# Four transformer blocks on eight cores: rings with rows 8 apart, one shift row per head, shared kv heads in block 1, paired value matmuls and a three-bank MLP

## What was changed

Eight things are changed together. (1) In the rings, a value's row stands at 8 times its number plus 0, 4 or 1, instead of in three solid runs of 16; peaks read 125 of the rows. (2) One shift row (127) per head: `k_ring` holds ones there, and each head's maxima go into its own head's row, with no copies for the other three. (3) The rows of neither kind are cleared by ten transfers out of a row of zeros in HBM, after block 0's attention, in place of the memset of `q_ring` and the per-block transfers of shift rows. (4) Block 1 projects, rounds, loads and stores 4 key and value heads and no copies. (5) The maxima of a group stand in columns of a 128-wide tile that is otherwise zero, and are turned by two transposes in place of matmuls with the identity. (6) Value matmuls of two key tiles are issued together. (7) The MLP has three banks for hidden tiles and a lag of three. (8) Some tiles move: block 1 and 2's first values to bank W[0], gates to W[0].

```diff
+APART = P // HD
+PART_AT = (0, 4, 1)
+RING_ROWS = (HD - 1) * APART + max(PART_AT) + 1
+SHIFT_ROW = P - 1
+SPARE_ROWS = [r for r in range(APART) if r not in PART_AT]
-LAGM = 2
+LAGM = 3
+MLP_RING = 3
...
+        def k_parts(l, part, c):
+            return (stage[0:P:P // KVW, 2 + part, 0, toks(c)] if l == 1 else stage[:, 2 + part, :, toks(c)]).bitcast(F32)
+        def ring_rows(ring, r):
+            return ring[PART_AT[r]:PART_AT[r] + (HD - 1) * APART + 1:APART]
+        def v_bank(l, c):
+            return OB if c else PK[2] if l == 0 else W[0]
+        def hid_bank(n):
+            return PK[(n - 1) % MLP_RING]
+        def kept_rows(gg):
+            return slice(Q4 * (gg % G), Q4 * (gg % G) + GH)
+        def max_of(gg):
+            return neg_max[:, gg % G, :, kept_rows(gg)]
...
             def load_k(l, c):
+                heads = KV if l == 1 else H
                 for r, part, ready in ((0, 0, "k_rounded"), (2, 0, "k_rounded"), (1, 1, "k_split")):
                     sp.wait_ge(S[ready], seq(l, c))
-                    sp.dma_start(k_ring[HD * r:HD * (r + 1), :, toks(c)].bitcast(F32), head_parts(2 + part, c)).then_inc(k_loaded[c], 16)
+                    sp.dma_start(ring_rows(k_ring, r)[:, 0:heads, toks(c)].bitcast(F32), k_parts(l, part, c)).then_inc(k_loaded[c], 16)
...
-                sp.dma_start(q_ring[SHIFT:SHIFT + GH, c, GH * g:GH * (g + 1), :].bitcast(F32),
-                             shift[SHIFT:SHIFT + GH, :].bitcast(F32).unsqueeze(1).broadcast_to([GH, GH, NC])).then_inc(S["shift_set"], 16)
+                sp.dma_start(q_ring[SHIFT_ROW:P, c, GH * g:GH * (g + 1), :].bitcast(F32),
+                             shift[kept_rows(gg), :].bitcast(F32)).then_inc(S["shift_set"], 16)
+            def clear_rings():
+                sp.wait_ge(S["ada_summed"], 2)
+                sp.wait_ge(S["rows_kept"], 16)
+                for ring in (q_ring, k_ring):
+                    for row in SPARE_ROWS:
+                        sp.dma_start(by_group(ring)[row:row + (HD - 1) * APART + 1:APART], row_of_all(ZEROS, HD, G)).then_inc(S["rings_cleared"], 16)
+                sp.wait_ge(S["rings_cleared"], 16 * 2 * len(SPARE_ROWS))
+                sp.dma_start(by_group(k_ring)[SHIFT_ROW:P], row_of_all(ONES, 1, G)).then_inc(S["ones_loaded"], 16)
...
-            pool.wait_ge(S["ada_summed"], 2)
-            nc.gpsimd.memset(q_ring[:].bitcast(F32), 0.0).then_inc(S["q_cleared"], 1)
...
-                project_part(K_BANK[c], D, c, "k_summed")
+                project_part(K_BANK[c], D, c, "k_summed", 1 if l == 1 else DT)
...
+                width = KVW if l == 1 else D
...
-                            last = mm(ps[:, V_BANK[c], D * i:D * (i + 1)], a[:, c, t, P * i:P * (i + 1)], w[:, t, 2 * D:3 * D],
+                            last = mm(ps[:, v_bank(l, c), D * i:D * i + width], a[:, c, t, P * i:P * (i + 1)], v_weights(l, w, t),
...
                 for qt in range(CT):
-                    last = mm(ps[SHIFT:SHIFT + GH, OB, NC + P * qt:NC + P * (qt + 1)], neg_max[:, gg, qt, :], ident[:], start=True, stop=True)
+                    last = turn(ps[:, OB, NC + P * qt:NC + P * (qt + 1)],
+                                neg_max[:, gg % G, qt, :], ident[:])
...
-                    if u >= 0 and u % 2 == 1:
+                    if u >= 0 and u % 4 == 3:
+                        values(l, u // GU, u % GU // 2 - 1)
                         values(l, u // GU, u % GU // 2)
...
-                if n > 2:
-                    pe.wait_ge(S["hid_split"], n - 2)
+                if n > MLP_RING:
+                    pe.wait_ge(S["hid_split"], n - MLP_RING)
...
                     if c == 1:
+                        if l == 0 and f == 0:
+                            dve.wait_ge(S["gates_ready"], 1)
+                            V.memset(neg_max[:], 0.0).then_inc(S["max_cleared"], 1)
```

More of the change, by code:

```diff
@@ L45 @@
 U = 2 * G * GU
+KV = 4
+KVW = KV * HD
 KR = 3 * HD
 SHIFT = 2 * Q4
+APART = P // HD
+PART_AT = (0, 4, 1)
+RING_ROWS = (HD - 1) * APART + max(PART_AT) + 1
+SHIFT_ROW = P - 1
+ONES_AT = P - KR
+ZEROS, ONES = range(2)
+SPARE_ROWS = [r for r in range(APART) if r not in PART_AT]
 MASK_BIG = 2.0 ** 100
@@ L129, in blocks_kernel @@
                   tscale, mask, sel, identity, out):
-    sel_scr = nc.dram_tensor("sel_rows", (P - KR + GH, GH * N), F32, kind="Internal").ap()
+    row_scr = nc.dram_tensor("zeros_ones", (2, GH * N), F32, kind="Internal").ap()
     mask_scr = nc.dram_tensor("mask_bias", (1, N), F32, kind="Internal").ap()
@@ L191, in blocks_kernel @@
         dist = sb_at(v0_at, "dist", [P, CT, N])
+        ada_rows = sb_at(v0_at, "ada_rows", [P, 2, N])
         z = sb("z", [P, NT, D])
@@ L195, in blocks_kernel @@
         h_lo = sb("h_lo", [P, 2, DT, NC], F32R)
-        q32 = sb("q32", [P, DT, NC])
+        v32_at = top[0]
         v32 = sb("v32", [P, CT, D])
+        low32 = sb_at(v32_at, "low32", [P, 2, NC])
         rows = sb("rows", [P, NROW, D])
@@ L219, in blocks_kernel @@
         neg_half = sb("neg_half", [P, NT])
-        neg_max = sb("neg_max", [P, 2 * G, CT, GH])
+        neg_max_at = top[0]
+        neg_max = sb("neg_max", [P, G, CT, P])
+        gain_rows = sb_at(neg_max_at, "gain_rows", [P, 3, D])
         neg_part = sb("neg_part", [P, 2, G, CT, GH])
@@ L275, in tiles, with q_parts @@
             return slice(CT * c, CT * (c + 1))
-        def head_parts(at, c):
-            return stage[:, at, :, toks(c)].bitcast(F32)
+        def q_parts(part, c):
+            return stage[:, part, :, toks(c)].bitcast(F32)
+        def k_parts(l, part, c):
+            return (stage[0:P:P // KVW, 2 + part, 0, toks(c)] if l == 1 else stage[:, 2 + part, :, toks(c)]).bitcast(F32)
+        def ring_rows(ring, r):
+            return ring[PART_AT[r]:PART_AT[r] + (HD - 1) * APART + 1:APART]
         def chunks(l):
@@ L285, in norm_bank, with k_head @@
             return W[0] if which != c and (l, which) != (0, 1) else W[1]
-        K_BANK, Q_BANK, V_BANK = TS, (OB, TS[0]), (PK[2], OB)
+        K_BANK, Q_BANK = TS, (OB, TS[0])
         MLP_BANK = TS
+        def v_bank(l, c):
[6 more added lines that the diff above has]
+            return neg_max[:, gg % G, :, kept_rows(gg)]
+        def k_head(l, i):
+            return i // GH if l == 1 else i
         def adds_row(l, which):
@@ L329, in _ @@
             sp.dma_start(mask_u8[:], mask).then_inc(S["ld_small"], 16)
-            sp.dma_start(sel_scr, sel).then_inc(S["sel_kept"], 16)
+            sp.dma_start(row_scr, sel[0:ONES_AT + 1:ONES_AT, :]).then_inc(S["rows_kept"], 16)
             def load_qkv(l):
@@ L358, in load_q @@
                     sp.wait_ge(S[ready], seq(l, c))
-                    sp.dma_start(q_ring[HD * r:HD * (r + 1), c, :, :].bitcast(F32), head_parts(part, c)).then_inc(q_loaded[c], 16)
+                    sp.dma_start(ring_rows(q_ring, r)[:, c, :, :].bitcast(F32), q_parts(part, c)).then_inc(q_loaded[c], 16)
             def spread_shift(l, gg):
@@ new lines, in by_group, with row_of_all @@
+            def by_group(ring):
+                flat = ring[:].bitcast(F32)
+                return flat.rearrange("p c (g j) n -> p (c g) (j n)", g=G // 2) if ring is q_ring else flat.rearrange("p (g j) n -> p g (j n)", g=G)
+            def row_of_all(row, rows, n):
+                return row_scr[row:row + 1, :].unsqueeze(1).broadcast_to([rows, n, GH * N])
+            def clear_rings():
[6 more added lines that the diff above has]
+                sp.dma_start(by_group(k_ring)[SHIFT_ROW:P], row_of_all(ONES, 1, G)).then_inc(S["ones_loaded"], 16)
@@ L371, in _ @@
             load_qkv(1)
+            clear_rings()
             for l in range(1, L):
                 if l == 1:
[L375 to L379, removed]
@@ L380, in _ @@
                     sp.wait_ge(S["mask_formed"], 1)
                     sp.dma_start(mask_scr, mask_row[:]).then_inc(S["mask_stored"], 16)
-                else:
+                if l == LAST:
                     sp.wait_ge(S["proj_done"], seq(l - 1, 1))
[L385 to L391, removed]
+                    sp.dma_start(by_group(q_ring)[SHIFT_ROW:P, 0:G // 2], row_of_all(ONES, 1, G // 2)).then_inc(S["ones_loaded"], 16)
@@ L613, in turn_normed, with project_part @@
                 last.then_inc(S["zt_ready"], 1)
-            def project_part(bank, at, c, done):
-                for i in range(DT):
+            def project_part(bank, at, c, done, parts=DT):
+                for i in range(parts):
                     for t in range(DT):
@@ L637, in project_q, with v_weights @@
                 project_part(Q_BANK[c], 0, c, "q_summed")
+            def v_weights(l, w, t):
+                w = w[:, t, 2 * D:3 * D]
+                return w.rearrange("p (k r) -> p k r", k=KV)[:, :, 0:HD] if l == 1 else w
             def project_v(l, c):
@@ L701, in attention0 @@
                 pe.wait_ge(S["o0_ready"], 2)
-                conditioning(ADA_REST, ada_rest, P * ADA_TILES[0], (OB, PK[2]))
```

(68 more changed lines are left out.)

19 lines of the change are left out of this document (7 added, 12 removed).

## What the kernel has to compute

```python
# block 0: one head of width 256
h = film(rmsnorm(x, norm1_w), cond, film1_w, film1_b)
x = x + softmax(Q @ K.T * D**-0.5) @ V @ proj_w + proj_b
# block 1: 16 query heads of 16, but only 4 key/value heads (HKV = 4, REP = 4)
h = _ln(x) * (1 + sc1) + sh1
k = (h @ wk.T).reshape(b, n, HKV, HD);  v = (h @ wv.T).reshape(b, n, HKV, HD)
scores = einsum('bqgrh,bkgh->bgrqk', q, k) / sqrt(HD)
x = x + g1 * (einsum('bgrqk,bkgh->bqgrh', softmax(scores), v).reshape(b, n, d) @ wo.T)
# block 2: 16 heads of 16; block 3: 16 heads of 16, with a distance term and a mask
scores = einsum('bhqd,bhkd->bhqk', q, k) / sqrt(hd) - torus_dist * torus_scale
# every block, after its attention
x = x + gate * (gelu(norm(x) @ w1 + b1) @ w2 + b2)
```

## Where the time went without the edit

| | |
|---|---|
| median time of 3 runs | 459.77 us (459.07 to 460.8) |
| span of the profiled execution | 458.7 us (slowest core; the others 452.9 to 455.4) |
| TensorE busy | 395.0 us (86%), mean granted clock 0.959 |
| VectorE / ScalarE / GpSimd busy | 274.5 / 217.4 / 156.0 us |
| TensorE in 150 to 175 us (block 1's attention) | busy 25.00 of 25.00 us, clock 1.00 |
| TensorE in 110 to 120 us | busy 8.65 us, granted clock 0.83 |
| TensorE in 225 to 250 us | busy 19.09 us |
| gap ahead of a values batch | from 163.30 to 163.63 us (scores before it start, it starts); from 163.06 to 163.30 between other groups |
| starts of two projection matmuls (L621), full clock | 106.07, 106.19 us |
| the gates' wait (L605 on L1291) | 5.0 us, once |
| q_ring memset on GpSimd | starts 61.93 us, lasts 6.92 us |
| gate rows done on GpSimd | 80.9 us |
| spare rows of k_ring by transfer | 2560 KB |
| k_ring and q_ring loads | 256 KB each, 6.4 and 10.8 us to landing; DMA at 104 to 133 GB/s from 95 to 112 us |

### One profiled run, no edit

How to read it: one execution, slowest core, us unless ns; L and a number is a source line. 1 busy time by engine, 2 the same in 40 slices (tenths; PEclk the granted TensorE clock), 3 DMA queues, 4 the chain that set the end, 5 groups by cost and what they waited for, 6 DMA issues and landing times. The chain is left out here.

```text
span 458.7 us, 7790 instructions; the slowest of 8 cores (452.9 to 458.7 us)
## 1 busy us (share of the span) xinstructions
PE 395.0 (86%) x2960; PEld 317.7 (69%) x2960; DVE 274.5 (60%) x611; ACT 217.4 (47%) x464; POOL 156.0 (34%) x240
## 2 busy tenths in 40 slices
PE   7789878996888999998977989999898977888777
PEld 5678567886775666577966966665597965555466
DVE  0842685553677767437466677765457444999442
ACT  3374322521045566844613056657735323977333
POOL 1893593100027400915020048205641013756010
PEclk9899995998889999999999789999999998999999
DMA  7996000898623200000096542200000779000000
GB/s 211 338 328 182 1 1 0 202 132 103 115 66 144 96 4 3 3 4 9 12 126 81 61 140 94 73 3 4 2 11 0 89 90 259 3 0 1 1 0 23
DMA packets 14224, 34.56 MB, mean 75 GB/s; under 512 B 1626, under 2 KB 10459, under 8 KB 12444
## 3 DMA queue, kind: packets, MB, share of 16 engines
q1 hardware_dynamic: 14188, 34.08, 34.1%
HBM read 24.90 MB, written 0.95 MB: 56 GB/s over the span
## 5 line engine op out<-in xcount | busy, mean ns | idle before, releaser
L1093 ACT ACTIVATE probsT<-ps 128x512 f32<-128x512 f32 x128 | 69.9, 594 | 39.1 <-PE ps L761 38.2
L430 POOL TENSOR_TENSOR rstd<-veps,neg_half 128x2 f32<-128x2 f32 x15 | 10.5, 700 | 171.1 <-DVE veps L1315 147.6
L761 PE MATMUL ps<-q_ring,k_ring 128*128 128x256 f32 x256 | 53.1, 299 | 4.2 <-DMA q_ring<-shift 3.4
L1432 DVE TENSOR_REDUCE neg_max<-ps 128x1 f32<-128x512 f32 x64 | 42.6, 687 | 19.5 <-PE ps L722 19.5
L761 PEld LDWEIGHTS ps<-q_ring,k_ring 128*128 128x128 f32 x256 | 44.8, 198 | 11.7 <-ACT probsT L1093 4.6
L1425 DVE TENSOR_REDUCE neg_part<-ps 128x2 f32<-128x512 f32 x64 | 40.6, 684 | 18.8 <-PE ps L714 18.8
L583 PE MATMUL ps<-ones 128*128 128x128 f32 x344 | 48.6, 297 | 2.3 <-DVE msq L1598 1.3
L1154 ACT ACTIVATE hid_hi<-ps,vec 128x256 fp32r<-128x256 f32 x56 | 26.5, 473 | 50.8 <-PE ps L937 50.8
L583 PEld LDWEIGHTS ps<-ones 128*128 128x128 f32 x344 | 46.1, 212 | 3.8 <-DVE msq L1598 1.3
L460 POOL TENSOR_TENSOR w_lo<-w,w_hi 128x256 fp32r<-128x256 f32 x64 | 47.4, 772 | 0.0
L1554 DVE TENSOR_TENSOR hid_lo<-ps,hid_hi 128x256 fp32r<-128x256 f32 x56 | 23.4, 422 | 29.7 <-ACT ps L1155 29.7
(11 more groups left out here) (160 smaller groups left out, 961.8 us busy)
## 6 DMA issues: line engine op xcount, KB each, us to landing
w<-in_w SPq DMA_DIRECT2D x8, 1024.0 KB, 7.7
k_ring<-stage SPq DMA_DIRECT2D x18, 256.0 KB, 6.4
q_ring<-stage SPq DMA_DIRECT2D x15, 256.0 KB, 10.8
ada_rest<-in_ada_w SPq DMA_DIRECT2D x1, 3584.0 KB, 27.2
w_qkv<-in_wqkv SPq DMA_DIRECT2D x4, 768.0 KB, 6.8
k_ring<-sel_rows SPq DMA_DIRECT2D x1, 2560.0 KB
w_o<-in_wo SPq DMA_DIRECT2D x3, 512.0 KB, 3.4
rows<-in_rows SPq DMA_DIRECT2D x1, 1152.0 KB, 14.6
```

The source lines that it names most:

```text
L761: last = mm(ps[:, TS[u % 2], NC * j:NC * (j + 1)], k_ring[:, i, P * kt:P * (kt + 1)], q_ring[:, c, i, :], start=True, stop=True)
L1093: A(probsT[:, u % PT, :], ps[:, TS[u % 2], :], ACT.Exp).then_inc(S["exp_done"], 1)
L1432: V.tensor_reduce(neg_max[:, gg, qt, j:j + 1], ps[:, bank, :], AX.X, ALU.max, negate=True).then_inc(S["max_done"], 1)
```

## Expected

TensorE, busy 395.0 of 458.7 us, was taken to bound the kernel. Terms of 6, 5, 4, 2.5, 3 and 3 us summed to about 23 us, discounted to 20: 440 us, range 430 to 451.

## Timing with the edit

Run time went down by 5.9%.

The changed kernel takes 433.01 us (431.78 to 433.32 in 4 runs) against 460.05 us (459.07 to 460.8 in 4 runs) for the kernel before: ratio 0.9411, 95% interval 0.9387 to 0.9436, so 27 us less. The forecast was 440 us with 430 to 451.

The account below looks back on a forecast made before the run.

Parts of the forecast that it names:

- turning the maxima: Attention of blocks 1 and 2: a turn takes 0.19 us as a transpose instead of 0.53; sixteen give 5 us.
- pairing the value matmuls: Value matmuls: 32 batches of two instead of 64, 0.1 to 0.15 us per tile-shape change saved, 4 us together.
- 5.0 us wait of TensorE for the gates: Wait for gates: stays at 5.0 us, one reason to discount the sum to 20 us.
- The third MLP bank: MLPs: TensorE runs one hidden tile further before needing VectorE's difference; 6 us back of waits of 6.1 and 2.7 us.
- TensorE has no idle time there, so less TensorE work shortens the stage: Attention of blocks 1 and 2: TensorE never idles, so only less TensorE work shortens the stage.
- Block 1's shared heads: Block 1's projections: 12 key matmuls fewer, 0.12 us each, and 24 value matmuls 64 columns wide; 2.5 us together.
- The loads: Block 1's start: 3 us from earlier clearing and smaller transfers; 3 us for other loads, spread over partitions, and lower clock.
- the way to the other side: Clearing 5.2 MB at 110 GB/s delays block 1's loads; stride slows six ring loads 3 us each: 465 us; slower 0.04.

## Review

### Why the prediction was right in total and where its steps missed

The forecast was 20 us less (440 us, range 430 to 451); measured were 27 us less, 433.0 us. That the total fell inside the range is partly luck: a gain of 9 us that the forecast had ruled out came, and of 9 us that it had counted for turning the maxima and for pairing the value matmuls the first part gave under 3 us and the second cost some 5 us.

**Main cause, missed: GpSimd's memset of the q ring.** Its removal is the largest part of the 27 us. The forecast named a 5.0 us wait of TensorE for the gates in block 0's first MLP pass and said that it stays. It did not ask why VectorE was late. In before, VectorE's instructions of two elements a partition beside GpSimd's 6.92 us memset lasted 7.50 us instead of 0.65 for the first and 6.96 us instead of 0.16 for the second; TensorE stood idle for 5.0 us and then had half clock (granted 0.50) for about 9 us. In the changed kernel the pass takes 16.5 us instead of 25.4. With the memset put back alone the changed kernel took 442.4 us instead of 433.0, and the pass 24.6 to 26.9 us again: 9.4 us, the largest piece.

The Trainium skill, SBUF — State Buffer, section "Who interferes with whom", says that VectorE in a two-port mode, which copy and tensor_scalar can enter, contends with GpSimd, and that the later of the two "fully blocks" for the whole instruction. The trace agrees on the length: 6.96 us for the COPY beside 6.92 us for the memset. It shows the order less clearly: the TENSOR_SCALAR ahead of that COPY is recorded 0.55 us before the memset, which is nearly all of the 0.65 us that it takes without one.

**The third MLP bank: right.** Forecast 6 us. With two banks and a lag of two put back the kernel took 440.7 us, 7.7 us more, and the wait for VectorE's split went from 1.6 to 9.6 us.

**Pairing the value matmuls: wrong sign.** Forecast 4 us gained, from fewer changes of tile shape. A pair does take 1.00 us instead of 1.14. But with the pairing alone taken out the kernel took 427.2 and 428.6 us, about 5 us less. The step that failed is "TensorE has no idle time there, so less TensorE work shortens the stage". It was read from 25 us of block 1, and over the whole stage it was nearly so: 0.8 us idle of 58.9 on a core that had full clock all through it. With pairs TensorE works 0.9 us less a stage and is idle 2.3 us longer (4.6 instead of 2.3 us), in waits for ScalarE's exponentials (2.5 us instead of 0.6) and for VectorE's normalised outputs (1.7 us instead of none). While a pair runs, no scores are made for ScalarE, which has two banks of them to live on; the order of the work also feeds the other engines.

**Turning the maxima: the size per instruction right, the sum not.** Each turn takes 0.20 us to the next matmul instead of 0.53, as forecast. The 5 us for sixteen did not come: with the transposes and without pairing TensorE works 56.4 to 56.5 us in a stage of turned scores, against 57.9 to 58.1 us before, so some 3 us less in two stages; and the stage takes 58.2 to 59.1 us, against 58.7 to 59.4 us before, both on cores that had full clock all through it. That comparison bounds the gain in time to under 1.5 us a stage; the transposes were not undone by themselves. The cores of before whose clock was halved for 3.4 us in that stage took 60.1 to 61.8 us; in the changed kernel no core's was.

**Block 1's shared heads: right.** Forecast 2.5 us; with all sixteen key and value heads put back the kernel took 436.2 us (two executions), so 3.1 us, of which 2.6 us are found in its stages.

**The loads: right in direction, for two reasons.** Forecast 3 us at block 1 and 3 us elsewhere, 6 us; the stretches ahead of the attention of the three blocks lost 9.7 us, of which the shared heads explain 1.8. Rows 8 apart are written at 217 to 273 GB/s, neighbouring ones at about 110, and in block 2 a load of the q ring lands after 4.9 us instead of 10.1. With neighbouring rows alone the kernel took 459.9 us, because clearing 5.2 MB then lasts until about 104 us and TensorE waits 20.3 us for block 1's first load. That is the way to the other side which the forecast named (465 us, clearing at 110 GB/s), with one part reversed: it had the wider spacing slow every ring load, and the spacing is what makes them fast. Clearing by transfers does not need it everywhere: in the kernel before, which has neighbouring rows, one transfer of 80 rows in place of the memset made the kernel 4 us faster (ratio 0.9913), with a first MLP pass 7 us shorter. The kernel before also cleared 80 rows of `k_ring` in one transfer, at 215 to 220 GB/s in its steady part. An estimate from that rate: both rings, 5.2 MB, would be cleared in 24 us without the spacing, where 16 neighbouring rows at a time took 48 us. No run tried it.

The pieces do not add up exactly: undone one at a time they give 9.4 + 7.7 + 3.1 - 5 = 15 us. The spacing acts through the clearing, so its own share is not a number that can be added. Of the 6.1 us that the stretch from the MLP to block 1's turned scores lost, 4.3 us are not divided between the earlier clearing, the spacing and the shift rows.

### What to carry to other kernels

When an engine waits for another one that is late, look at the durations of the late one's instructions: a two-element instruction that lasts 7 us names its culprit by its neighbour on the timeline; here a long memset on GpSimd was a stall on VectorE. Count a gain on the busiest engine only after asking what the other engines live on while it works a longer batch; a stage with no idle time can still be made slower by an order that saves work. Judge a transfer by which partitions it writes as well as by its bytes.

### What the runs showed of the hardware that was not expected

- The write rate of a transfer into 16 partitions depends on their distance: about 110 GB/s side by side, 217 GB/s and more 8 apart in the ring loads (some 205 in the clearing), with the same bytes in the same pieces. The Trainium skill, SBUF — State Buffer, section "Door 1: The DMA port swizzle", has the rate set by how many of 16 ports the partitions reach, at 27.2 GB/s each, and gives the port by bits 2 to 4 and bit 6 of the partition number. An estimate by that page: 16 neighbours reach 4 ports, 109 GB/s; 16 rows 8 apart reach 8, 218 GB/s. The trace agrees in the long stretches, 106 to 111 and 217 to 221 GB/s; single slices of 0.5 us go to 162 and to 273 GB/s, where one transfer follows another.
- A memset of 128 x 8192 on GpSimd (6.92 us) held VectorE's copy of two elements a partition for 6.96 us. The memset of 128 x 1024 that the change puts on VectorE itself takes 0.91 us.
- An idle stretch of 5.0 us of TensorE was followed by about 9 us of work at granted clock 0.50, so the wait cost the pass more than its own length: with the same two banks, 25.4 us with the stall and 17.9 us without.
- A stage of turned scores took 60.0 to 60.1 us on all eight cores in after and 58.7 to 61.8 us before, where the clock was halved on most cores.
